# Banded attention: rotary partner rows by a second projection, or by a DMA exchange

### What does this kernel compute?

```python
def _apply_rope(x):
    ...
    x1, x2 = jnp.split(x, 2, axis=-1)
    rot = jnp.concatenate([-x2, x1], axis=-1)
    return x * cos + rot * sin
def proj(Wm, bm):
    y = hidden_states @ Wm.T + bm
    return y.reshape(b, s, NH, HD).transpose(0, 2, 1, 3)
q = _apply_rope(proj(Wq, bq))
k = _apply_rope(proj(Wk, bk))
v = proj(Wv, bv)
...
scores = jnp.einsum('bhnqd,bhnkd->bhnqk', qb, kcat) * scale
scores = jnp.where(valid[None, None], scores, -1e30)   # each query sees 128 keys back
attn = jax.nn.softmax(scores, axis=-1)
ctx = jnp.einsum('bhnqk,bhnkd->bhnqd', attn, vcat)
...
return merged @ Wo.T + bo
```

### What does the change do?

The second projection is dropped. A unit is now both pairs of heads of one kind for 512 tokens, and one unit is made in a step, in steps 3, 4, 7 and 0 of eight. ScalarE copies the two products with their bias from PSUM to SBUF ("lift"). Four DMAs exchange the 32-row halves of each head from that copy into the buffer `qk`; VectorE multiplies the copy by the cosines; GpSimd multiplies the exchanged rows by the sines and then adds. The high part is taken two steps after the lift and the keys' remainder three steps after it. The comments that name the engines are inserted in this cut diff.

```diff
-QKV = 8 * P + GH * HD
-NB0 = 10
+QKV = 4 * P + GH * HD
+NB0 = 6
...
-    w_qk, w_v = sb("a0_w_qk", [P, 8 * P]), sb("a0_w_v", [P, GH * HD])
+    w_qk, w_v = sb("a0_w_qk", [P, 4 * P]), sb("a0_w_v", [P, GH * HD])
     rope = sb("a0_rope", [P, 2, 2, CH])
-    NQK = 4
-    qk = sb("a0_qk", [P, NQK, CH])
+    qk, lifted_qk = sb("a0_qk", [P, 2, 2, CH]), sb("a0_lifted_qk", [P, 2, CH])
...
-    NU = G * 8
-    HEAD, LOOP, TAIL = range(-4, TB), range(TB, NB + TB), range(TB, NB + 4)
+    NU = G * 4
+    HEAD, LOOP, TAIL = range(-5, TB), range(TB, NB + TB), range(TB, NB + 4)
...
-        first, r = {4: 0, 5: 2, 0: 4, 1: 6}, s % 8
-        g = (s + 4) // 8 if r >= 4 else s // 8
+        kind, g, n = {3: ("qk", (s + 5) // 8, 0), 4: ("qk", (s + 5) // 8, 1), 7: ("qk", (s + 5) // 8, 2), 0: ("qk", s // 8, 3),
+                      1: ("v", s // 8, 0), 2: ("v", s // 8, 1)}.get(s % 8, ("", -1, 0))
         if g < 0 or last and g >= G:
             return []
-        if r in first:
-            return [("qk", g * 8 + first[r] + i) for i in range(2)]
-        return [("v", g * 2 + (r == 2))] if r in (7, 2) else []
+        return [(kind, g * (4 if kind == "qk" else 2) + n)]
...
 # SyncE
+                    for u in range(4 * g, 4 * g + 4):
+                        sp.wait_ge(lifted, ONE + b * NU + u + 1)
+                        for half in range(4):
+                            to, of = half * 32, (half ^ 1) * 32
+                            sp.dma_start(qk[to:to + 32, u % 2, :, :], lifted_qk[of:of + 32, :, :]).then_inc(swapped, 16)
...
 # GpSimd
                 def add_rotation(u):
+                    _, c, _ = unit(u)
+                    pool.wait_ge(swapped, ONE + (b * NU + u + 1) * 64)
+                    nc.gpsimd.tensor_tensor(qk[:, u % 2, :, :], qk[:, u % 2, :, :],
+                                            sin[:, None, tokens(c)].to_broadcast([P, 2, CH]), ALU.mult).then_inc(turned, 1)
+                    pool.wait_ge(turned, ONE + b * NU + u + 1)
                     pool.wait_ge(rotated, ONE + b * NU + u + 1)
-                    nc.gpsimd.tensor_tensor(qk[:, u % NQK, :], rope[:, u % 2, 0, :], rope[:, u % 2, 1, :], ALU.add).then_inc(qk_ready, 1)
+                    nc.gpsimd.tensor_tensor(qk[:, u % 2, :, :], qk[:, u % 2, :, :], rope[:, u % 2, :, :], ALU.add).then_inc(qk_ready, 1)
...
-                for u in range(0, NU, 4):
-                    for stage, at in ((add_rotation, u), (add_rotation, u + 1), (split_queries, u), (split_queries, u + 1),
-                                      (add_rotation, u + 2), (add_rotation, u + 3)):
-                        stage(at)
-                    if u % 8:
-                        scatter.step(pool, b * G + u // 8)
+                for u in range(0, NU, 2):
+                    add_rotation(u)
+                    add_rotation(u + 1)
+                    split_queries(u)
+                    if u % 4:
+                        scatter.step(pool, b * G + u // 4)
...
 # TensorE
-                    for half in range(2):
-                        at = ((kind * 2 + pair) * 2 + half) * P
-                        ins = nc.tensor.matmul(banks[:, half, :], w_qk[:, at:at + P], xnb[:, tokens(c)], start=True, stop=True)
+                    for pair in range(2):
+                        at = (kind * 2 + pair) * P
+                        ins = nc.tensor.matmul(banks[:, pair, :], w_qk[:, at:at + P], xnb[:, tokens(c)], start=True, stop=True)
...
 # VectorE
-                    dve.wait_ge(projected, ONE + b * NU + u + 1)
+                    dve.wait_ge(lifted, ONE + b * NU + u + 1)
                     dve.wait_ge(qk_ready, ONE + b * NU + max(u - 1, 0))
-                    banks = pair_of(("qk", u), last)
-                    for half, table in ((0, cos), (1, sin)):
-                        at = g % G * NB0 + (kind * 2 + pair) * 2 + half
-                        ins = nc.vector.scalar_tensor_tensor(rope[:, u % 2, half, :], banks[:, half, :], biases[:, at:at + 1],
-                                                             table[:, tokens(c)], ALU.add, ALU.mult)
-                    ins.then_inc(rotated, 1)
+                    nc.vector.tensor_tensor(rope[:, u % 2, :, :], lifted_qk[:], cos[:, None, tokens(c)].to_broadcast([P, 2, CH]),
+                                            ALU.mult).then_inc(rotated, 1)
...
-                    for what, u in units_at(s - 2, last):
+                    for what, u in units_at(s - 3, last):
                         if what == "qk" and unit(u)[2]:
                             split_keys(u)
...
 # ScalarE
+                def lift(u):
+                    g, _, kind = unit(u)
+                    act.wait_ge(projected, ONE + b * NU + u + 1)
+                    act.wait_ge(swapped, ONE + (b * NU + u) * 64)
+                    act.wait_ge(rotated, ONE + b * NU + u)
+                    act.wait_ge(k_lo_ready if u % 2 else q_lo_ready, ONE + b * NU // 2 + u // 2)
+                    for pair in range(2):
+                        at = g % G * NB0 + kind * 2 + pair
+                        ins = nc.scalar.activation(lifted_qk[:, pair, :], pair_of(("qk", u), last)[:, pair, :], ACT.Identity,
+                                                   bias=biases[:, at:at + 1])
+                    ins.then_inc(lifted, 1)
...
-                    for what, u in units_at(s - 1, last):
-                        if what == "qk":
-                            keep_high(u)
                     if is_block(s, last):
                         exponentiate(s)
                     for what, u in units_at(s, last):
-                        if what == "v":
-                            keep_values(u)
+                        (lift if what == "qk" else keep_values)(u)
+                    for what, u in units_at(s - 2, last):
+                        if what == "qk":
+                            keep_high(u)
```

More of the change, by code:

```diff
@@ L222, in banded_attention @@
     projected, rotated, qk_ready = sem("a0_projected"), sem("a0_rotated"), sem("a0_qk_ready")
+    lifted, swapped, turned = sem("a0_lifted"), sem("a0_swapped"), sem("a0_turned")
     hi_ready, q_lo_ready, k_lo_ready = sem("a0_hi_ready"), sem("a0_q_lo_ready"), sem("a0_k_lo_ready")
@@ L231, in banded_attention @@
     NB = G * TB
-    NU = G * 8
-    HEAD, LOOP, TAIL = range(-4, TB), range(TB, NB + TB), range(TB, NB + 4)
+    NU = G * 4
+    HEAD, LOOP, TAIL = range(-5, TB), range(TB, NB + TB), range(TB, NB + 4)
     def unit(u):
-        return u // 8, u // 4 % 2, u // 2 % 2, u % 2
-    def split_before(u):
-        return u // 4 * 2 + u % 2
+        return u // 4, u // 2 % 2, u % 2
     def is_block(m, last):
@@ L246, in units_at @@
     def units_at(s, last):
-        first, r = {4: 0, 5: 2, 0: 4, 1: 6}, s % 8
-        g = (s + 4) // 8 if r >= 4 else s // 8
+        kind, g, n = {3: ("qk", (s + 5) // 8, 0), 4: ("qk", (s + 5) // 8, 1), 7: ("qk", (s + 5) // 8, 2), 0: ("qk", s // 8, 3),
+                      1: ("v", s // 8, 0), 2: ("v", s // 8, 1)}.get(s % 8, ("", -1, 0))
         if g < 0 or last and g >= G:
             return []
-        if r in first:
-            return [("qk", g * 8 + first[r] + i) for i in range(2)]
-        return [("v", g * 2 + (r == 2))] if r in (7, 2) else []
-    uses = [[use for s in range(-4, stop) for use in ([("score", s)] if is_block(s, last) else []) + units_at(s, last)]
+        return [(kind, g * (4 if kind == "qk" else 2) + n)]
+    uses = [[use for s in range(-5, stop) for use in ([("score", s)] if is_block(s, last) else []) + units_at(s, last)]
             for last, stop in ((False, LOOP.stop), (True, TAIL.stop))]
@@ L287, in _ @@
                     weights = qkv_dram[:, g, :]
-                    sp.wait_ge(projected, ONE + b * NU + g * 8)
-                    sp.dma_start(w_qk[:], weights[:, 0:8 * P]).then_inc(qk_loaded, 16)
+                    sp.wait_ge(projected, ONE + b * NU + g * 4)
+                    sp.dma_start(w_qk[:], weights[:, 0:4 * P]).then_inc(qk_loaded, 16)
                     sp.wait_ge(v_projected, ONE + b * 2 * G + 2 * g)
-                    sp.dma_start(w_v[:], weights[:, 8 * P:]).then_inc(v_loaded, 16)
+                    sp.dma_start(w_v[:], weights[:, 4 * P:]).then_inc(v_loaded, 16)
+                    for u in range(4 * g, 4 * g + 4):
[3 more added lines that the diff above has]
+                            sp.dma_start(qk[to:to + 32, u % 2, :, :], lifted_qk[of:of + 32, :, :]).then_inc(swapped, 16)
         @block.gpsimd
@@ L296, in add_rotation @@
                 def add_rotation(u):
-                    pool.wait_ge(rotated, ONE + b * NU + u + 1)
[L299 to L302, removed]
-                    nc.gpsimd.tensor_tensor(qk[:, u % NQK, :], rope[:, u % 2, 0, :], rope[:, u % 2, 1, :], ALU.add).then_inc(qk_ready, 1)
+                    _, c, _ = unit(u)
[3 more added lines that the diff above has]
+                    pool.wait_ge(turned, ONE + b * NU + u + 1)
+                    pool.wait_ge(rotated, ONE + b * NU + u + 1)
```

(49 more changed lines are left out.)

### What did one profiled run look like?

One profiled execution on the slowest core, in us unless ns is written; L12 is line 12 of the kernel. 1 busy time (PEld: TensorE's weight loads), 2 busy tenths in 40 slices (PEclk: granted clock), 3 DMA queues, 4 the chain that ended last, 5 costly groups with the idle time before them and its releaser, 6 DMA issues. The chain is left out here.

```text
span 2548.3 us, 44473 instructions
## 1 busy us (share of the span) xinstructions
PE 2221.1 (87%) x12896; PEld 1368.8 (54%) x12897; DVE 1493.6 (59%) x3217; ACT 1308.3 (51%) x3175; POOL 763.2 (30%) x688
## 2 busy tenths in 40 slices
PE   3799999999999989999125999999999999996991
PEld 3577777777777766666122344443444444432671
DVE  6566666666666652222355777776777777771232
ACT  1355555555555545555100465665666666665440
POOL 0433433433434311111547113231322313110115
PEclk9999999999999999999556799998999999999896
DMA  7000000000000011111210000000000000001112
GB/s 255 26 16 16 27 20 16 16 17 16 27 19 16 16 40 36 39 38 39 72 29 9 0 1 1 1 10 1 1 4 7 1 1 9 1 1 54 51 45 73
DMA packets 53802, 67.97 MB, mean 27 GB/s; under 512 B 9313, under 2 KB 42977, under 8 KB 52962
## 3 DMA queue, kind: packets, MB, share of 16 engines
q1 hardware_dynamic: 43618, 45.03, 5.5%
q0 software_dynamic: 9984, 20.47, 2.6%
HBM read 41.35 MB, written 24.12 MB: 26 GB/s over the span
## 5 line engine op out<-in xcount | busy, mean ns | idle before, releaser
L1330 ACT ACTIVATE a_probT<-ps 128x512 f32<-128x512 f32 x1024 | 558.2, 598 | 349.5 <-PE ps L1175 349.2
L1238 DVE TENSOR_REDUCE a_halfmax<-ps 128x2 f32<-128x1024 f32 x512 | 616.5, 1222 | 179.7 <-PE ps L1124 162.9
L1175 PE MATMUL ps<-a_qm,a_padded 128*128 128x512 f32 x1024 | 380.4, 453 | 5.1 <-ACT a_probT L1330 5.1
L1065 POOL TENSOR_SCALAR a_padded<-a_ks,strip 128x1024 fp32r<-128x1024 f32 x64 | 180.9, 2842 | 599.6 <-PE ps L1175 594.6
L1175 PEld LDWEIGHTS ps<-a_qm,a_padded 128*128 128x128 f32 x1024 | 176.9, 190 | 237.4 <-ACT a_probT L1330 153.2
L1124 PE MATMUL ps<-a_ks,a_qs 32*128 32x512 f32 x1024 | 269.4, 522 | 26.3 <-DVE a_halfmax L1238 11.3
L1186 PE MATMUL ps<-a_probT,a_vaug 128*32 128x512 f32 x2048 | 278.7, 617 | 0.7 <-ACT a_probT L1330 0.7
L344 PE MATMUL ps<-a_xnb,a_w_qk 128*128 128x512 f32 x512 | 254.1, 621 | 27.1 <-DMA a_w_qk<-in_qkv 19.5
L303 POOL TENSOR_TENSOR a_qk<-a_rope 128x512 f32<-128x512 f32 x128 | 161.7, 1274 | 377.0 <-DVE a_rope L438 375.7
L537 ACT ACTIVATE a_ctxT<-ps,bias 128x128 f32<-128x128 f32 x256 | 80.3, 365 | 375.3 <-PE ps L399 375.3
L391 PEld LDWEIGHTS ps<-a_v,a_probT 128*128 128x128 f32 x1920 | 228.9, 192 | 47.0 <-issue 39.8
(11 more groups left out here) (183 smaller groups left out, 3279.6 us busy)
## 6 DMA issues: line engine op xcount, KB each, us to landing
a_w_qk<-in_qkv SPq DMA_DIRECT2D x16, 512.0 KB, 3.5
e_xt<-rows_in SPq DMA_DIRECT2D x120, 64.0 KB, 1.7
rows_out<-e_y POOLq DMA_DIRECT2D x120, 64.0 KB, 1.8
rows_in<-n_zeros SPq DMA_DIRECT2D x1, 4864.0 KB, 29.9
up<-in_up SPq DMA_DIRECT2D x2, 2048.0 KB, 15.6
down<-in_down SPq DMA_DIRECT2D x2, 2048.0 KB, 7.5
rows_in<-n_zeros SPq DMA_DIRECT2D x1, 2816.0 KB, 39.2
x<-in_x SPq DMA_DIRECT2D x8, 256.0 KB, 4.4
```

The costliest lines, as they stand in the source:

```text
L1065: nc.gpsimd.tensor_scalar(padded[:, k % 2, i, :], ks[:, k % 2, :].bitcast(F32), strip[:, 2 + i:3 + i], None, ALU.mult).then_inc(padded_rea ...
L1175: nc.tensor.matmul(ps[:, 4 + (k * NSCORE + u) % 3, :], padded[:, k % 2, i, kt * P:(kt + 1) * P], qm[:, k % 2, qc * CH:(qc + 1) * CH], star ...
L1238: nc.vector.tensor_reduce(halfmax[:, k % 2, t, 2 * pair:2 * pair + 2, c], banks, AX.X, ALU.max, negate=True).then_inc(dve_free, 1)
L1330: nc.scalar.activation(probT[:, u % NPB, :], ps[:, 4 + (k * NSCORE + u) % 3, :], ACT.Exp, scale=HD1 ** -0.5).then_inc(exped, 1)
```

### What were the times without the change?

| what | value |
| --- | --- |
| time, median of 3 runs | 2544.72 us (2542.25 to 2547.67) |
| time of the profiled execution | 2550.02 us |
| its span in the profile | 2548.3 us |
| TensorE matmul busy, whole span | 2221.1 us (87%) |
| VectorE, ScalarE, GpSimd busy, whole span | 1493.6, 1308.3, 763.2 us |
| banded attention | lies between about 130 and 1000 us of the span |
| TensorE busy from 130 to 1000 us | 832.98 of 870 us |
| VectorE, ScalarE, GpSimd busy there | 536.24, 474.06, 300.43 us |

### Did it help?

Change in run time: +3.6%.

The changed kernel takes 2639.89 us (median of 4 runs, 2633.36 to 2650.18) against 2545.47 us before (4 runs, 2542.25 to 2547.67). The ratio is 1.0356, with a 95% interval of 1.0322 to 1.0389: 94 us slower, where a gain of 72 us was forecast. The profiled execution took 2650.18 us, with a span of 2648.5 us.

The account below looks back on a forecast made before the run. With TensorE relieved, a chain through ScalarE and VectorE was to bind: groups of about 53 us fall to 48 to 49, about 4.5 us gained in each of 16, 72 us in all, giving 2472 us (range 2430 to 2525).

Parts of the forecast that it names:

- TensorE sets the pace, and half of the query and key projections are worth 126 us: Banded attention: TensorE busy 193.41 of 200 us; dropping 256 of 512 projection records saves 7.9 us in each of 16 groups.
- A chain through ScalarE and VectorE costs 6.0 us in a step with a unit: Four unit steps: exponentials 2.1 us, lift two copies of 0.59, cosine product about 1.3, normalising and first masked head about 1.2.
- The two short steps cost a stall of ScalarE for the high parts: Two short steps: keys' high part asked some 8 us after the lift, ready after about 9; ScalarE waits, delaying split and masks.
- The exchange takes about 3.5 us, and 9 us go by until GpSimd is done: After each lift: 512 KB moved in 3.5 us, then two GpSimd operations of twice 1.27 us, about 9 us in all.
- GpSimd's added work stays off the path: GpSimd over the stage: some 160 us of added work delays nothing except through its latency.
- A group of eight steps takes 48 to 49 us and the gain is 72 us: Each of 16 groups: from about 53 us to 48 to 49 us, a gain of about 4.5 us each.
- The strongest way to the other side: Exchange DMAs needing 10 us or more stall ScalarE every unit by over 2 us; near 2600 us; slower overall: chance 0.07.

### Why was the prediction wrong?

The prediction took the right bottleneck, the right saving on TensorE and the right kind of danger, and then priced a chain of stages that left TensorE out. The main cause of the loss is the place of the new copy from PSUM, the lift, behind the exponentials in ScalarE's order. With only the lift moved ahead of them, the kernel took 2523.01 us where the changed kernel took 2639.89 us: 0.9879 and 1.0356 of the kernel before. Of the 128 us by which the traces of the two differ in the attention, 84 lie in the two short steps of a group, in which no queries, keys or values are projected, and 39 in the four steps in which a unit is projected.

- **TensorE sets the pace, and half of the query and key projections are worth 126 us.** Right as work. With each projection issued twice in the changed kernel, 74 us came on top: 79 us in the steps with a projection, of which the short steps gave 37 back through a better clock and less waiting (by traces of single executions).
- **A chain through ScalarE and VectorE costs 6.0 us in a step with a unit.** This is the step that failed. It counted exponentials, lift, cosine product, normalising and masks. The loop also runs through TensorE: the next projection needs the PSUM banks that the lift frees, the transposes stand behind the projection, and the next exponentials behind the transposes. It closes in 6.95 us in the trace, and in 6.2 us, TensorE's own work, with the lift moved ahead. The larger loss lies where the prediction had no wait of TensorE at all. Where no projection follows, TensorE holds its transposes back until the normalised context has come, which waits for the cosine product and so for the lift: 52.6 us of waiting in all, 46 of them in the first short step, against 2.1 us before.
- **The two short steps cost a stall of ScalarE for the high parts.** No such stall showed: ScalarE never stood waiting for GpSimd's sums. These steps took 5.7 to 8.7 us, where TensorE needs 4.5, for another reason: TensorE waited for the normalised context, and where it had stood idle for 2.2 or 3.7 us it then ran at 1.2 GHz, and the context's sixteen matmul records, which take 1.97 us elsewhere, took 3.52 us. The granted clock from 430 to 630 us fell from 0.98 to 0.88. The prediction had no term for it. It is a consequence: with the lift moved the clock was 0.97.
- **The exchange takes about 3.5 us, and 9 us go by until GpSimd is done.** Roughly right: from the end of a lift at 610.51 to the end of the addition at 619.55 us it is 9.0 us, and neither TensorE, VectorE nor ScalarE stood waiting for the exchange. With the exchange left out 49 us came back, and with the lift moved as well only 18 us. The likely way, read from the traces and not isolated by a run, is that the exchange sets when GpSimd works, and GpSimd's operations and VectorE's cosine product exclude each other: products of 1.22 us took up to 3.18 us. The one ahead of the first short step was late in every group with the exchange, and in one of 16 without it. The prediction has no term for this.
- **GpSimd's added work stays off the path.** Half wrong. Besides that collision, the copy of the next sequence's inputs came too late behind a scatter: 28.8 us of waiting in three places against 1.0 us before. With only this copy moved ahead of the scatter the changed kernel took 2621.38 us, 19 us less by ratio.
- **A group of eight steps takes 48 to 49 us and the gain is 72 us.** This was the size that the change could reach, not what it reached: a group took 58.7 us. With the lift, the inputs' copy and the keys' split reordered, a group took 48.6 us and the kernel 2494.65 us, 57 us less than before. That this meets the forecast's 48 to 49 us is in part luck, for that sum held a stall of ScalarE that did not show. The rest up to 72 us is mostly the later start: the first context copy came at 116.1 us and not at 106.9 us.

The strongest way to the other side was named as a slow exchange. The time did end above the 2600 us given there, but not in this way: with the exchange left out the kernel still took 2598.30 us.

Not settled by a run of its own is the collision's part in the 49 us of the exchange. In the traces 20 us of them lie in the first short step, behind the cosine product, and 31 us in the second, at the lower clock, less 10 us lost elsewhere. The same collision accounts for a first short step near 6 us in the kernel with the three stages reordered: the step takes 4.8 us behind a product of 1.4 us and 5.6 to 6.3 us behind one of 2.2 us, and 4.6 us in every group where the exchange is left out with the lift moved.

### What carries over to other kernels?

When a change gives an engine a new stage, look for the loop in which that stage lies, through every engine that takes its stages in a fixed order and through every buffer that is written again, TensorE's banks included; busy shares below 60% say nothing about it. Put the copy that frees a bank ahead of long work that does not depend on it. Here TensorE ran at its lower clock behind its waits, so that a wait cost more than its own length. And when VectorE and GpSimd both get new operations on SBUF, see in the trace whether they meet: here the one that started first kept its length and the other was late by nearly the rest of it.

### What did the runs show that was not expected?

- In the changed kernel a float32 product of two SBUF operands on VectorE (128x1024) took 1.22 us alone and up to 3.18 us while GpSimd worked; GpSimd's addition took 2.36 us alone and up to 3.34 us. Before the change the rotation had one operand in PSUM and varied by 14 ns in 740.
- After one idle wait of 2.17 us TensorE's records took nearly twice as long for about 8 us (3.52 us for the sixteen that take 1.97 us), and in that kernel the granted clock was 0.77 from 600 to 622.7 us.
- Adding 126 us of matmuls to the changed kernel raised the granted clock from 0.88 to 0.94 and cost only 74 us.
